# Quantising, turning and storing the fp4 weights inside the first sequence's attention

## The diff under test

The turning jobs are split: the first NJ (Mamba and int8 weights) stay in the set-up, the fp4 jobs (up to NJ4) move into pass -1. The set-up no longer makes any engine wait for the stores; PE waits only for the last copies out of PSUM. SyncE stores the other weights, loads the fp4 weights behind them in slot 0 of pass -1, and stores the fp4 results in slot 56. DVE quantises the six half matrices in slots 12 to 17, PE turns them in slots 36 to 49 through PSUM banks 0 to 2 (instead of all eight), DVE and ACT copy them out one slot later. All engines wait for both groups of stores at slot 92. The buffers of the set-up lie elsewhere, the fp4 results have a place of their own, and the int8 cast is done in place. The quantising itself is unchanged.

```diff
+        FRONT, FP4_IN, FP4_DVE, FP4_PE, FP4_OUT, FREE = 0, 2, 12, 36, 56, 92
+        def setup_bank(n):
+            return n % 8 if n < NJ else n % 3
 @block.sync
-            for s, w in ((0, l1_gate), (1, l1_up)):
-                sp.dma_start(s_fp4[s][0:GP, :], w.rearrange("(p j) d -> p (j d)", j=8)).then_inc(loaded["fp4"].sem, 16)
...
-            sp.wait_ge(stored.sem, 16 * (STORES + 1))
+            def load_fp4():
+                sp.wait_ge(setup_ps.sem, NJ)
+                sp.wait_ge(a_neg.sem, 2)
+                for s, w in ((0, l1_gate), (1, l1_up)):
+                    sp.dma_start(s_fp4[s][0:GP, :], w.rearrange("(p j) d -> p (j d)", j=8)).then_inc(loaded["fp4"].sem, 16)
+                sp.dma_start(s_fp4[2].rearrange("p (j k) -> p j k", j=KD),
+                             l1_down.rearrange("(j p) k -> p j k", p=P)).then_inc(loaded["fp4"].sem, 16)
+                sp.wait_ge(stored.sem, 16 * STORES)
...
             def one(b):
                 for j in range(SLOTS):
+                    if first(b) and j == FRONT:
+                        store_weights()
+                        load_fp4()
+                    if first(b) and j == FP4_OUT:
+                        store_fp4()
+                    if first(b) and j == FREE:
+                        sp.wait_ge(stored4.sem, 16 * STORES4)
 @block.scalar
-            act.wait_ge(stored.sem, 16 * (STORES + 1))
...
+                    n = NJ + j - FP4_PE - 1
+                    if first(b) and NJ <= n < NJ4 and n % 2:
+                        evict(n)
 @block.vector
-            for s in range(3):
-                rows, cols = (GP, 8 * D) if s < 2 else (P, KD * FI)
-                half = cols // 2
-                for c in range(2):
-                    for k in range(QOPS):
-                        quantise(s_fp4[s][0:rows, c * half:(c + 1) * half], wtmp[0:rows, 0:half], w_am, w_sc, w_inv, 0, wquant,
-                                 QOPS * (2 * s + c), k)
-                    dve.wait_ge(wquant.sem, QOPS * (2 * s + c + 1))
...
-            dve.wait_ge(stored.sem, 16 * (STORES + 1))
+            def fp4_weights(part):
+                s, c = divmod(part, 2)
+                rows, cols = (GP, 8 * D) if s < 2 else (P, KD * FI)
+                half = cols // 2
+                dve.wait_ge(loaded["fp4"].sem, 16 * 3)
+                if part:
+                    dve.wait_ge(wquant.sem, QOPS * part)
+                for k in range(QOPS):
+                    quantise(...)
...
+                    if first(b) and FP4_DVE <= j < FP4_DVE + 6:
+                        fp4_weights(j - FP4_DVE)
+                    n = NJ + j - FP4_PE - 1
+                    if first(b) and NJ <= n < NJ4 and n % 2 == 0:
+                        evict(n)
 @block.tensor
-            pe.wait_ge(stored.sem, 16 * (STORES + 1))
...
+                    if first(b) and 0 <= j - FP4_PE < NJ4 - NJ:
+                        turn_weights(NJ + j - FP4_PE)
```

More of the change, by code:

```diff
@@ L218, in block_kernel @@
         a_neg = signal("a_neg")
-        stored = signal("stored")
+        stored, stored4 = signal("stored"), signal("stored4")
         passed = {eng: signal(f"passed_{n}") for n, eng in enumerate((nc.vector, nc.gpsimd, nc.tensor, nc.sync))}
@@ L416, in exists, with first @@
             return not isinstance(b, int) or 0 <= b < B
+        def first(b):
+            return isinstance(b, int) and b == -1
         def take_bank(pe, b, piece, r, n):
@@ L458, in block_kernel @@
         s_wout = [carve(arena_m, KD * DI, view="p (j k) -> p j k", j=KD) for _ in range(2)]
-        s_int = [carve(arena_m, NF * D) for _ in range(3)]
+        s_flt = [carve(arena_m, NF * D) for _ in range(3)]
         s_alog = carve(arena_m, 2 * NM * NS, view="p (r m n) -> p r m n", r=2, m=NM)
-        s_fp4 = [carve(arena_m, 8 * D) for _ in range(2)] + [carve(arena_m, KD * FI)]
         d_win = [carve(arena_m, KD * 2 * DI, view="p (k n) -> p k n", k=KD) for _ in range(2)]
         d_wx = [carve(arena_m, NM * P, view="p (m c) -> p m c", m=NM) for _ in range(2)]
+        d_wout = [carve(arena_m, NM * D, view="p (m d) -> p m d", m=NM) for _ in range(2)]
+        d_dn0 = carve(arena_m, NF * D, view="p (k n) -> p k n", k=NF)
+        d_gu0_flat = carve(arena_m, NF * D)
+        d_gu0 = [d_gu0_flat.bitcast(BF16)[:, c * KD * FH:(c + 1) * KD * FH].rearrange("p (k n) -> p k n", k=KD) for c in range(2)]
         assert at[0] <= 23552
         at[0] = 0
[L466 to L471, removed]
+        s_fp4 = [carve(arena_m, 8 * D) for _ in range(2)] + [carve(arena_m, KD * FI)]
+        d_gu1_flat = carve(arena_m, 2 * KD * FI)
+        d_gu1 = [d_gu1_flat[:, c * KD * FI:(c + 1) * KD * FI].rearrange("p (k n) -> p k n", k=KD) for c in range(2)]
+        d_dn1 = carve(arena_m, NI * D, view="p (k n) -> p k n", k=NI)
+        assert at[0] <= 12288
         wtmp = xnT[:, :, :].rearrange("p k t -> p (k t)")
@@ L496, in block_kernel @@
                          d_dn0[:, k0:k0 + 2, :].rearrange("p k c -> p (k c)"), P))
-        for s, dst in ((0, gT1), (1, uT1)):
+        NJ = len(jobs)
+        for s, dst in ((0, d_gu1[0]), (1, d_gu1[1])):
             v = s_fp4[s].rearrange("p (j d) -> p j d", j=8)
@@ L505, in block_kernel @@
             w = P if k < NI - 1 else RI
-            jobs.append(("fp42", [(P, v[:, j, k * P:k * P + w]) for j in range(KD)], dT1[0:w, k, :], P))
-        NJ = len(jobs)
-        STORES = 12
+            jobs.append(("fp42", [(P, v[:, j, k * P:k * P + w]) for j in range(KD)], d_dn1[0:w, k, :], P))
+        NJ4 = len(jobs)
+        STORES, STORES4 = 10, 3
+        FRONT, FP4_IN, FP4_DVE, FP4_PE, FP4_OUT, FREE = 0, 2, 12, 36, 56, 92
         small_loads, mamba_loads = 2 + 2 * 5, 2 * (1 + 2 + 1 + 1)
+        def setup_bank(n):
+            return n % 8 if n < NJ else n % 3
         block = ctx.enter_context(nc.Block())
@@ L526, in _ @@
             for s, w in ((0, l0_gate), (1, l0_up), (2, l0_down)):
-                sp.dma_start(s_int[s].bitcast(I32).rearrange("p (j d) -> p j d", j=w.shape[0] // P),
+                sp.dma_start(s_flt[s].bitcast(I32).rearrange("p (j d) -> p j d", j=w.shape[0] // P),
                              w.rearrange("(j p) d -> p j d", p=P)).then_inc(loaded["ffn"].sem, 16)
-            for s, w in ((0, l1_gate), (1, l1_up)):
-                sp.dma_start(s_fp4[s][0:GP, :], w.rearrange("(p j) d -> p (j d)", j=8)).then_inc(loaded["fp4"].sem, 16)
-            sp.dma_start(s_fp4[2].rearrange("p (j k) -> p j k", j=KD),
-                         l1_down.rearrange("(j p) k -> p j k", p=P)).then_inc(loaded["fp4"].sem, 16)
             with nc.allow_non_contiguous_dma(reason="a few kilobytes of vectors"):
@@ L541, in _ @@
                     sp.dma_start(s_alog[:, r, :, :], w["Alog"].rearrange("(m p) n -> p m n", p=P)).then_inc(loaded["small"].sem, 16)
[L543 to L555, removed]
@@ L556, in _, with store_weights @@
-            sp.wait_ge(stored.sem, 16 * (STORES + 1))
+            def store_weights():
+                sp.wait_ge(setup_act.sem, NJ // 2)
+                sp.wait_ge(setup_dve.sem, (NJ + 1) // 2)
+                for r in range(2):
+                    sp.dma_start(kept[f"U{r}"].rearrange("p (k n) -> p k n", k=KD), d_win[r][:, :, 0:DI]).then_inc(stored.sem, 16)
+                    sp.dma_start(kept[f"Z{r}"].rearrange("p (k n) -> p k n", k=KD), d_win[r][:, :, DI:2 * DI]).then_inc(stored.sem, 16)
+                    sp.dma_start(kept[f"X{r}"].rearrange("p (m c) -> p m c", m=NM), d_wx[r]).then_inc(stored.sem, 16)
+                    sp.dma_start(kept[f"O{r}"].rearrange("p (m d) -> p m d", m=NM), d_wout[r]).then_inc(stored.sem, 16)
+                sp.dma_start(kept["A0"], d_gu0_flat).then_inc(stored.sem, 16)
+                sp.dma_start(kept["B0"].rearrange("p (k n) -> p k n", k=NF), d_dn0).then_inc(stored.sem, 16)
@@ new lines, in store_fp4 @@
+            def store_fp4():
+                sp.wait_ge(setup_act.sem, NJ4 // 2)
+                sp.wait_ge(setup_dve.sem, (NJ4 + 1) // 2)
+                sp.dma_start(kept["B1"], d_gu1_flat).then_inc(stored4.sem, 16)
+                sp.dma_start(kept["A1"][:, 0:(NI - 1) * D].rearrange("p (k n) -> p k n", k=NI - 1),
+                             d_dn1[:, 0:NI - 1, :]).then_inc(stored4.sem, 16)
+                sp.dma_start(kept["A1"][0:RI, (NI - 1) * D:NI * D], d_dn1[0:RI, NI - 1, :]).then_inc(stored4.sem, 16)
@@ L660, in _ @@
             pool.memset(vx[:, :, :, HD:2 * HD], 1.0).then_inc(const_set.sem, 1)
-            pool.wait_ge(stored.sem, 16 * (STORES + 1))
             def causal_mask(b, _, gu):
@@ L737, in one @@
                 for j in range(SLOTS):
+                    if first(b) and j == FREE:
+                        pool.wait_ge(stored.sem, 16 * STORES)
+                        pool.wait_ge(stored4.sem, 16 * STORES4)
                     ab, ja = spot(b, j + 3)
@@ L755, in _, with evict @@
             act.activation(Aneg[:, :, :, :], Aneg[:, :, :, :], ACT.Copy, scale=-1.0).then_inc(a_neg.sem, 1)
-            for n in range(1, NJ, 2):
```

(55 more changed lines are left out.)

## What the kernel has to compute

```python
x = x + attention0(layernorm(x), Wq, Wk, Wv, Wo)        # 16 heads, squared scores, causal
x = x + int8_ffn(layernorm(x), w_gate, w_up, w_down)    # 256 -> 768 -> 256
x = x + mamba_both_ways(layernorm(x), ...)              # 16 states, scan over 512 tokens
x = x + fp4_ffn(layernorm(x), l1_gate, l1_up, l1_down)  # 256 -> 704 -> 256

def fp4_quant_dequant(x):            # of inputs and of weights, blocks of 16
    xb = x.reshape(shape[:-1] + (shape[-1] // 16, 16))
    scale = jnp.maximum(jnp.max(jnp.abs(xb), -1, keepdims=True) / 6.0, 1e-12)
    idx = jnp.searchsorted(_MID, jnp.abs(xb / scale))
    return (_GRID[idx] * jnp.sign(xb) * scale).reshape(shape)
```

## Where the time went without the edit

| what | value |
|---|---|
| the profiled execution's own time | 6731.3 us |
| its span | 6729.6 us |
| median time | 6741.94 us |
| PE busy | 5027.9 us (75%) |
| POOL busy | 4928.8 us (73%) |
| DVE busy | 4791.3 us (71%) |
| ACT busy | 4129.1 us (61%) |

### One profiled run, no edit

How to read it: one execution, slowest core, us unless ns; L and a number is a source line. 1 busy time by engine, 2 the same in 40 slices (tenths; PEclk the granted TensorE clock), 3 DMA queues, 4 the chain that set the end, 5 groups by cost and what they waited for, 6 DMA issues and landing times.

```text
span 6729.6 us, 82733 instructions
## 1 busy us (share of the span) xinstructions
PE 5027.9 (75%) x21900; PEld 3136.3 (47%) x21900; DVE 4791.3 (71%) x6116; ACT 4129.1 (61%) x6696; POOL 4928.8 (73%) x3914
## 2 busy tenths in 40 slices
PE   3787777778778777877768777777877777787666
PEld 2344444454445444454444545444444544545444
DVE  3157777676877778687676867767687776868774
ACT  1366666666666666666666666666666666666563
POOL 0077777777777877778777777878777777777785
PEclk6678888888888888888888888888888888888777
DMA  3011111111111111111111111111111111111110
GB/s 111 15 43 38 51 45 47 38 47 45 50 51 47 45 42 45 46 51 50 40 50 40 50 45 48 45 38 53 40 50 51 47 47 38 45 46 48 37 46 26
DMA packets 152792, 308.76 MB, mean 46 GB/s; under 512 B 20870, under 2 KB 58310, under 8 KB 149926
## 3 DMA queue, kind: packets, MB, share of 16 engines
q1 hardware_dynamic: 152278, 302.80, 14.4%
HBM read 285.90 MB, written 16.84 MB: 45 GB/s over the span
## 4 chain that ended last, share of the span: by engine, by line
PE 47%; DVE 17%; issue 13%; POOL 11%; ACT 10%; DMA 1%; DVEq 0%; SPq 0%; POOLq 0%; ACTq 0%
PE psum L1497 8%; PE psum L1307 8%; POOL arena_m L723 5%; DVE arena_m L1214 4%; PE psum L1351 4%; PE psum L1422 3%; PE psum L1477 3%; PE psum L1430 3%; DVE arena_m L1164 3%; POOL arena_m L734 3%; PE psum L1385 3%; PE psum L1367 2%; PE psum L1439 2%; DVE arena_m L1225 2%; PE psum L1413 2%
## 5 line engine op out<-in xcount | busy, mean ns | idle before, releaser
L723 POOL TENSOR_TENSOR arena_m<-bS,arena_m 128x512 f32<-128x512 f32 x2048 | 2621.8, 1297 | 305.6 <-PE psum L1497 231.3
L1214 DVE TENSOR_TENSOR_SCAN arena_m<-psum,arena_m 128x512 f32<-128x512 f32 x2048 | 2448.0, 1209 | 322.4 <-POOL arena_m L723 193.6
L1497 PE MATMUL psum<-ident,arena_m 128*128 128x128 f32 x8192 | 1437.2, 312 | 540.1 <-DVE arena_m L1225 289.2
L734 POOL TENSOR_TENSOR arena_m<-arena_m,hc 128x512 f32<-128x512 f32 x1024 | 1307.3, 1277 | 569.0 <-ACT hc L951 345.7
L943 ACT ACTIVATE psum<-arena_m,Aneg 128x512 f32<-128x512 f32 x2048 | 1396.1, 690 | 428.2 <-DVE arena_m L1214 382.9
L1497 PEld LDWEIGHTS psum<-ident,arena_m 128*128 128x128 f32 x8192 | 1103.8, 160 | 1180.5 <-issue 535.6
L1225 DVE SCALAR_TENSOR_TENSOR arena_m<-psum,Ct,arena_m 128x512 f32<-128x512 f32 x1024 | 747.3, 730 | 379.8 <-PE psum L1497 375.0
L1307 PE MATMUL psum<-arena_a 64*128 64x512 f32 (+3 forms) x2048 | 829.2, 528 | 205.3 <-ACT arena_a L815 79.4
L951 ACT ACTIVATE hc<-psum,Ct 128x512 f32<-128x512 f32 x1024 | 696.3, 680 | 375.3 <-PE psum L1497 300.7
L815 ACT ACTIVATE arena_a<-psum 128x384 f32<-128x384 f32 (+1 forms) x768 | 401.8, 525 | 452.9 <-PE psum L1307 425.5
L1307 PEld LDWEIGHTS psum<-arena_a 64*128 64x128 f32 x2048 | 369.6, 208 | 541.3 <-issue 231.9
(11 more groups left out here) (151 smaller groups left out, 7216.9 us busy)
## 6 DMA issues: line engine op xcount, KB each, us to landing
bS<-brow SPq DMA_DIRECT2D x512, 256.0 KB, 3.2
wB<-kept_B SPq DMA_DIRECT2D x16, 1408.0 KB, 6.2
wU<-kept_U SPq DMA_DIRECT2D x32, 512.0 KB, 4.5
wZ<-kept_Z SPq DMA_DIRECT2D x32, 512.0 KB, 4.6
wO<-kept_O SPq DMA_DIRECT2D x32, 512.0 KB, 4.8
wA<-kept_A SPq DMA_DIRECT2D x16, 768.0 KB, 5.6
wB<-kept_B SPq DMA_DIRECT2D x16, 768.0 KB, 4.3
wA<-kept_A SPq DMA_DIRECT2D x16, 640.0 KB, 4.2
```

The source lines that it names most:

```text
L723: pool.tensor_tensor(hb[s % HBS][:, m, :], bS[:, s % 2, :], du[r][:, m, :], ALU.mult).then_inc(m_dbu.sem, 1)
L734: pool.tensor_tensor(yT[:, 2 + i, :], yT[:, 2 + i, :], hc[:, i, :], ALU.add).then_inc(m_yl.sem, 1)
L1214: dve.tensor_tensor_scan(v, EB[j % EBS], v, 0.0, ALU.mult, ALU.add).then_inc(m_scan.sem, 1)
L1497: ins = pe.transpose(HT[pos % 2][:, m * P:(m + 1) * P], hb[s % HBS][:, m, i * P:(i + 1) * P], ident[:, :])
```

## Timing with the edit

Faster: a run takes 1.1% less time than it did.

The changed kernel takes 6667.24 us (median of four runs, 6658.83 to 6680.16); the kernel before, timed again beside it, 6743.27 us (6723.36 to 6750.02). The ratio is 0.9894, with a 95% interval of 0.9866 to 0.9921: faster by 76 us by the medians and 71 us by the ratio, with an interval of about 53 to 90 us. The time is 0.8 us under the low end of the forecast range, and the forecast gain was 48 us.

A forecast was written before the change was run, and what follows sets the result against it. PE was taken to bound the first attention. A 73 us earlier start, less 17 us of PE stall and 6 us of moved turning, gives 50 us, 48 with slower transfers: 6694 us, range 6668 to 6722.

The forecast's parts named there:

- The layer norm: First sequence, before the first attention: layer norm starts at about 44 us instead of 117.2, so the sequence starts 73 us earlier.
- The turning behind it: Set-up, between the arrival of ACT's small vectors and the first layer norm: some 9 us of turning.
- VectorE was expected to be free for the quantising: First attention: DVE free at about 66 us, fp4 loads landing about then, 47 us of quantising ending near 114 us.
- TensorE was expected to stall: First attention, PE's first product of the second head group: waits for DVE's first division, some 17 us.
- The moved turning: First attention, where PE is the bound: turning moved there counts 3.9 us, with copies perhaps 6 us.
- The wait at slot 92: The later wait for the stores, at slot 92: should find them done; no time was put on it.
- The passes behind: Passes after the first attention: unchanged, so what is left of the gain, 50 us or 48, reaches the end.
- The feared case: First attention and later passes: lower TensorE clock and worse meeting engines eat over 48 us, about 6755 us; no separate chance.

## Afterwards

### Why the gain was larger than forecast

**The main cause is the earlier start of the first sequence.** Its scan starts at 310.8 us instead of 367.8 us; 57.0 us of the 76 us are shown there, and a second pair of profiles gave 58.5 us (310.9 against 369.4). The forecast was 48 us: of the 28 us that it fell short by the medians, 9 lie before that scan and are accounted for below; the other 19 lie behind it, and their cause stays open. The 57.0 us are made of 80.9 us of earlier layer norm (36.31 against 117.20 us), less 23.1 us in which TensorE waits for VectorE, less 1.6 us in the rest of the attention, plus 0.8 us. Taking away the wait for the stores alone, with all fp4 work back in the set-up, brought the layer norm to 93.98 us and the kernel a gain of 19.5 us (ratio 0.9961, 0.9945 to 0.9977); so the larger part of the head start is the fp4 load, quantising and turning that no longer stand in front.

**The layer norm was expected at 44 us, 73 us earlier; it came at 36.3 us, 80.9 us earlier.** This term was mis-sized, by a second effect of the same edit that the forecast named but left out of its sum: the fp4 loads no longer stood ahead of the small vectors in the queue. Issuing one 512-element vector took 1.62 us instead of 10.89 us (10.70 us with those loads put back in front), and ScalarE could begin at 26.15 us instead of 36.29 us. The turning behind it was rightly sized: the layer norm came 10.2 us after ScalarE began, forecast as 9 us.

**VectorE was expected to be free for the quantising 22 us after the layer norm began, with its data there about then, and to be done near 114 us.** It was free after 21.4 us (57.74 us), waited 6.0 us for the loads behind the stores, and was done at 112.03 us. Its end was right within 2 us, but by luck: it was free 8 us sooner than forecast, and the loads, forecast to cost no wait, took 6 of these away.

**TensorE was expected to stall some 17 us; it stalled 23.1 us.** The mechanism was right: VectorE works in order, so its first division, which TensorE needs, stands behind all six half matrices. The size follows from the step above: TensorE reached that point 8 us sooner than forecast, and the quantising ended only 2 us sooner. With the six halves spread between the divisions, the wait was gone and the first scan started at 289.2 us, 21.6 us earlier.

**The moved turning was expected to cost about 6 us; the rest of the attention grew by 1.6 us.** TensorE did spend time on it, 9.1 us for the 44 transposes, as the groups of that stretch of the changed kernel show (count, busy us and mean ns behind the shapes):

```profile
L1303 PE MATMUL psum<-ident,arena_m 88*128 88x88 f32 (+2 forms) x44 | 9.1, 350 | 0.0
```

Up to the product behind the third division this cost 6.4 us, as forecast: from the product behind the first division the changed kernel took 59.31 us (112.80 to 172.11), the kernel before 52.92 us (170.63 to 223.55). Behind it 4.8 us came back, because TensorE's granted clock rose from 0.50 (up to 173 us) to 1.00 (from 176 us on), its higher level; the kernel before had 0.50 from end to end (72.90 us). The products there ran in about half the time: sixteen of form 128x256 in 0.86 us, before the rise in 1.51 us. The forecast had no such rise in it.

```profile
161.34 1.51 PE L1375 MATMUL psum<-arena_a,vx 128*32 128x256 f32 x16
162.78 0.85 PE L1303 MATMUL psum<-ident,arena_m 88*128 88x88 f32 x4
...
170.96 1.22 PE L1303 MATMUL psum<-ident,arena_m 88*128 88x88 f32 x6
172.11 1.94 PE L1375 MATMUL psum<-arena_a,vx 128*32 128x512 f32 x8
...
179.64 0.86 PE L1375 MATMUL psum<-arena_a,vx 128*32 128x256 f32 x16
```

**The wait at slot 92 was expected to find the stores done.** It did: they were issued at 181.3 to 182.1 us and landed within 6.1 us, long before the Mamba layer, whose first convolution begins at 253.33 us after a wait of 9.71 us for ScalarE, against 9.63 us in the kernel before.

**The passes behind were taken as unchanged, so that all that is left reaches the end.** The program there is unchanged, but this step is the one that the runs do not bear out. The median gain is 76 us in the first comparison and 75 us in a second one of five rounds (ratio 0.9895, 0.9875 to 0.9916; both ratios give 71 us), 12 to 19 us more than the first scan's head start; and the version without TensorE's wait was 21.6 us ahead at the scan and only 6.7 us ahead at the end (in another comparison it gained 90.8 us on the kernel before, some 15 us more than the 76 us here). Behind the scan the times of profiled executions run from 6329.2 to 6359.9 us for the changed kernel and stand at 6361.8 and 6348.2 us for the kernel before. A longer time goes with a lower granted clock: in the first 200 us behind the scan it was 0.77 in one execution of the kernel before and 0.82 in the other, which then took 745.4 and 738.6 us up to the first output. The changed kernel took 733.7 us there on the chip where the kernel before took 738.6 us, and 738.8 us on the chip where the version without TensorE's wait took 747.3 us, so 5 to 8.5 us may belong to the change. Whether it makes these passes shorter stays open all the same: the spread of single executions is as large as the effect, and the interval of the gain just reaches down to 57 us (6730.91 times 0.0084 is 56.5).

**The feared case, a lower clock through the first attention and some 6755 us, did not come about.** The clock stayed at its lower level through TensorE's wait and for some 60 us behind it, but there it had been low before the change too.

### What to carry to other kernels

Set-up work that only a late stage needs stands with its full time in front of the first stage; moved into a stage in which its engine is idle, it costs only what it delays there, here 25 of 81 us. Place such work by the engine's own order: put it between the operations that the bottleneck waits for, as the version without TensorE's wait did, or behind them (not tried here), and look at when its data lands. Before trusting a start-up gain to show in full at the end, compare the same point of the work in both traces, and profile each kernel twice: here the start repeated within 1.6 us and the rest of one kernel varied by 31 us. Of the 21.6 us that the better place won at the start, only 6.7 us were seen at the end in one comparison, some 15 us in another.

### What the runs showed of the hardware

TensorE can be busy and yet stay at the lower clock. In the kernel before it was busy 65.56 of 72.90 us in the second part of the attention, at a granted clock of 0.50 (the lower of its levels, 1.2 GHz) throughout, for the most part with products whose stationary side had 64 rows or 32 columns (64x128, 128x32; 177 of 206). In the changed kernel, and in the one with the halves spread, the clock rose in this stretch behind the 88-row transposes (0.58 and 0.59 on average). The Trainium skill, "TensorE: Matmul & The Clock Gate", section "What's actually happening", says that the throttled state is the default and that activity releases it. TensorE's wait in the changed kernel agrees with it (0.01 of 23.10 us busy, 0.50); the busy stretch of the kernel before is not what one would expect from it. Which of the instructions raised the clock was not tried.

A short load can cost its queue far more than its bytes: a vector of 512 single elements, 2 KB, took 10.89 us to issue behind 2.1 MB more of queued loads, and 1.62 us without them; with those loads put back in front it took 10.70 us again:

```profile
16.26 10.70 SPq L551 DMA_DIRECT2D convb<-in_L_attn_f_convb  x1
```
